# A graph kernel on one core: more tiles counted on TensorE, and another schedule of its node stages

### Which function is being tuned?

```python
def _rgcn_conv(x, src, dst, edge_type, edge_weight, W, root, bias):   # twice, N = 6250 nodes, E = 100000 edges
    xj = x[src]
    m = 0
    for r in range(4):
        m = m + (edge_type == r)[:, None] * (xj @ W[r])
    return segment_sum(m * edge_weight[:, None], dst, N) + x @ root + bias

h = maximum(layernorm(x), 0)
x = x + rgcn(relu(rgcn(h, W1, root1, b1)), W2, root2, b2)
h = maximum(layernorm(x), 0)
x = x + conv(h, ...)        # a third layer over the same edges: y = h @ W_l1, gather y[src],
                            # products with edge values, segment sum over dst, linear
```

### What does the change do?

The head has 8 bodies (128 tiles) in each relational layer and the rounds are 41. It is counted in 11 batches, six of 12 slots and five of 16. The stage of pair 0, the first pair of blocks, is number 20 in place of 16; stages 16 to 19 start one body later than they would, and stages 20 to 23 follow each other after three slots. The number of stages is the same (24), and stage 23, with three blocks, still starts one slot after the last gathered supertile. `SWAP` is also the number after which the load of X for layer 2 is issued. The table copy of a layer-2 stage is at tick 8, and the zeroing of the third layer's sums is done in three parts at each of two late stages (before: in one part at each of six). Two buffers share memory with `HOT_KEY`.

```diff
-HEAD_BODIES = 7
+HEAD_BODIES = 8
 HEAD_TILES = HEAD_BODIES * BODY_TILES
-PHASES = ((4, 8, 2, 96), (3, 12, 4, 48), (2, 16, 3, 0))
-BATCH_SLOTS = 15
-BUILD_SLOTS = 8
-SUM_SLOTS = 6
-ADD_SLOTS = 8
+PHASES = ((4, 8, 4, 96), (3, 12, 4, 48), (2, 16, 3, 0))
+LENGTHS = (12,) * 6 + (16,) * 5
+ADD_SLOTS = 5
 LAST_ADD_SLOTS = 4
 HEAD_COLS = max(batch * R * width for width, batch, _, _ in PHASES)
 P_HEAD = 256
-SWAP = 16
+GAP = 16
+SWAP = 20
 
 
 
...
 LAST_BLOCKS = NODE_STS - LAST * PAIR
-ZERO_COLS = -(-PAIRS * PAIR_COLS // (LAST - SWAP - 1))
-ZEROS = STAGES + LAST - SWAP - 1
+ZERO_PARTS = 3
+ZERO_COLS = -(-PAIRS * PAIR_COLS // ((LAST - SWAP - 1) * ZERO_PARTS))
+ZEROS = STAGES + (LAST - SWAP - 1) * ZERO_PARTS
 OUT_STEPS = N // PAIR_COLS
 OUT_REST = N - OUT_STEPS * PAIR_COLS
 LAG = 26
...
+            yield m, sum(LENGTHS[:m]), width, batch, tile + turn * batch, done
             m, done = m + 1, done + batch
 
 
 BATCHES = sum(turns for _, _, turns, _ in PHASES)
-assert BATCHES * BATCH_SLOTS + LAST_ADD_SLOTS <= (FIRST_STAGE + SWAP) * BODY
+
+
+def build_slots(m):
+
+    return LENGTHS[m] // 2
+
+
+def sum_slots(m):
+
+    return LENGTHS[m] - build_slots(m) - 1
+
+
+def stage_slot(q):
+
+    if q < GAP:
+        return (FIRST_STAGE + q) * BODY + 1
+    if q < SWAP:
+        return (FIRST_STAGE + q + 1) * BODY + 1
+    return (FIRST_STAGE + LAST) * BODY + 1 - 3 * (LAST - q)
+
+
+def ready_round(q):
+
+    return FIRST_STAGE + q + (1 if GAP <= q < SWAP else 0)
+
+
+def tables_ahead(q):
+
+    return sum(stage_slot(k) + 8 <= stage_slot(q) + 1 for k in range(STAGES))
+
+
+def updates_ahead(q):
+
+    return sum(k <= q or stage_slot(k) + 1 < stage_slot(q) + 8 for k in range(STAGES))
+
+
+assert len(LENGTHS) == BATCHES and sum(LENGTHS) + LAST_ADD_SLOTS <= stage_slot(SWAP)
 assert FIRST_STAGE + LAST == ROUNDS
 
 
...
         TB = sb("TB", [P, 2, PAIR, F])
-        TB_LAST = sb("TB_LAST", [P, LAST_BLOCKS, F])
+        TB_LAST = HOT_KEY[:, :, :].rearrange("p k c -> p (k c)")[:, 0:LAST_BLOCKS * F].rearrange("p (c f) -> p c f", f=F)
...
         OH = sb("OH", [P, 2, ST_TILES, WINDOW])
-        GS = sb("GS", [P, 2, ST_TILES, F])
+        GS = HOT_KEY[:, :, :].rearrange("p k c -> p (k c)")[:, 0:2 * ST_TILES * F].rearrange(
+            "p (s v f) -> p s v f", s=2, v=ST_TILES)
 
         MSG = WORK[:, :, 0:ST_TILES, 0:2 * F].rearrange("p s v (h f) -> p s v h f", f=F)
         DOT = sb("DOT", [P, ST_TILES, 3, MUL])
...
                 for q in range(STAGES):
-                    tick = slot - ((FIRST_STAGE + q) * BODY + 1)
+                    tick = slot - stage_slot(q)
                     if 0 <= tick < ticks:
-                        stages(tick, q, pair_of(q), FIRST_STAGE + q, PAIR if q < LAST else LAST_BLOCKS,
+                        stages(tick, q, pair_of(q), ready_round(q), PAIR if q < LAST else LAST_BLOCKS,
                                SWAP < q < LAST)
 
             with e.If(nb > FAST_BODIES):
...
             nc.gpsimd.memset(BD[:, :, :], 0.0).then_inc(s_bdz, 1)
-            swapped = LAG + SWAP
+            swapped = LAG + GAP
             nc.gpsimd.iota(LEASTI[:, 0:swapped * BODY_TILES], [[1, swapped], [0, BODY_TILES]], base=2 - LAG,
                            channel_multiplier=0).then_inc(s_cstep, 1)
             nc.gpsimd.iota(LEASTI[:, swapped * BODY_TILES:], [[1, FAST_BODIES - swapped], [0, BODY_TILES]],
...
                     scale_and_shift(1, q, b * PAIR, blocks)
+                if late and tick in (3, 5, 7) and ready < GEN_BODIES:
+                    at = ((q - (SWAP + 1)) * ZERO_PARTS + (tick - 3) // 2) * ZERO_COLS
+                    nc.vector.memset(ACC[:, 0, at:at + ZERO_COLS], 0.0).then_inc(s_zero, 1)
                 if tick == 6 and ready < GEN_BODIES:
                     end = b * PAIR_COLS + blocks * P if q < LAST else NODES
                     nc.vector.memset(ACC[:, 1, b * PAIR_COLS:end], 0.0).then_inc(s_zero, 1)
-                    if late:
-                        nc.vector.memset(ACC[:, 0, ds((q - (SWAP + 1)) * ZERO_COLS, ZERO_COLS)], 0.0
-                                         ).then_inc(s_zero, 1)
                 if tick == 9:
                     v.wait_ge(r_mm[2], q + 1)
                     nc.vector.tensor_tensor(x1, x1, rows(B_ROOT), ALU.add).then_inc(r_ev[2], 1)
...
                     for m, start, width, batch, tile, done in batches():
-                        k = slot - start - BATCH_SLOTS
+                        k = slot - start - LENGTHS[m]
                         slots = ADD_SLOTS if m + 1 < BATCHES else LAST_ADD_SLOTS
                         if 0 <= k < slots:
                             add_head(share(k, slots, batch), slot, m, width, tile, done)
                         k = slot - start
-                        if 0 <= k < BUILD_SLOTS:
-                            for a in share(k, BUILD_SLOTS, batch):
+                        if 0 <= k < build_slots(m):
+                            for a in share(k, build_slots(m), batch):
                                 head_onehots(done + a, tile + a, width)
 
                 def head_onehots(count, t, width):
...
                     nc.scalar.activation(H[:, 0:wide], PS[:, B_TR, 0:wide], ACT.Copy).then_inc(ht_ready[2], 1)
-                if tick == 9:
+                if tick == 8:
...
                                 for half in range(2):
                                     act.wait_ge(h_pc[n], (done + a) * 2 + half + 5)
                                     nc.scalar.activation(slab[:, a, half * cols:(half + 1) * cols],
                                                          PS[:, B_PIECE[half], 0:cols], ACT.Copy).then_inc(h_ev[n], 1)
-                        if k == BUILD_SLOTS + SUM_SLOTS:
+                        if k == LENGTHS[m] - 1:
                             act.wait_ge(h_sum[n], m + 2)
...
 
-                    pe.wait_ge(t_ev[2], max(q, 1) if apart else q + 1)
+                    pe.wait_ge(t_ev[2], tables_ahead(q) + 1 if apart else q + 1)
...
 
-                    pe.wait_ge(x_ev, min(q + 3, STAGES + 1) if apart else q + 2)
+                    pe.wait_ge(x_ev, updates_ahead(q) + 1 if apart else q + 2)
...
                                 count_edges(done + a, HI * R * width // 2)
-                        elif BUILD_SLOTS <= k < BUILD_SLOTS + SUM_SLOTS:
-                            sum_rows(k - BUILD_SLOTS, batch, R * width, done)
-                        elif k == BUILD_SLOTS + SUM_SLOTS:
+                        elif build_slots(m) <= k < LENGTHS[m] - 1:
+                            sum_rows(k - build_slots(m), sum_slots(m), batch, R * width, done)
+                        elif k == LENGTHS[m] - 1:
                             head_product(m, batch, width)
 
                 def count_edges(count, half_cols):
...
 
-                def sum_rows(k, batch, group, done):
+                def sum_rows(k, slots, batch, group, done):
                     slab = ARENA[:, 0:batch * HI * group].rearrange("p (a c) -> p a c", a=batch)
                     if k == 0:
                         pe.wait_ge(h_ev[n], (done + batch) * 2 + 2)
                         if done:
                             pe.wait_ge(h_add[n], done)
-                    for hi in share(k, SUM_SLOTS, HI):
+                    for hi in share(k, slots, HI):
                         rows = X[:, hi, :] if n == 0 else ACC[:, 0, hi * P:(hi + 1) * P]
                         last = nc.tensor.matmul(PS[:, B_HEAD, 0:batch * group], rows,
                                                 slab[:, :, hi * group:(hi + 1) * group],
                                                 start=hi == 0, stop=hi == HI - 1)
-                    if k == SUM_SLOTS - 1:
+                    if k == slots - 1:
```

More of the change, by code:

```diff
@@ L108, in batches @@
         for turn in range(turns):
-            yield m, m * BATCH_SLOTS, width, batch, tile + turn * batch, done
+            yield m, sum(LENGTHS[:m]), width, batch, tile + turn * batch, done
             m, done = m + 1, done + batch
 BATCHES = sum(turns for _, _, turns, _ in PHASES)
-assert BATCHES * BATCH_SLOTS + LAST_ADD_SLOTS <= (FIRST_STAGE + SWAP) * BODY
+def build_slots(m):
[15 more added lines that the diff above has]
+assert len(LENGTHS) == BATCHES and sum(LENGTHS) + LAST_ADD_SLOTS <= stage_slot(SWAP)
 assert FIRST_STAGE + LAST == ROUNDS
```

### What does the profiler show before the change?

One profiled execution on the slowest core, in us unless ns is written; L12 is line 12 of the kernel. 1 busy time (PEld: TensorE's weight loads), 2 busy tenths in 40 slices (PEclk: granted clock), 3 DMA queues, 4 the chain that ended last, 5 costly groups with the idle time before them and its releaser, 6 DMA issues.

```text
span 2785.6 us, 49903 instructions
## 1 busy us (share of the span) xinstructions
PE 2248.1 (81%) x13973; PEld 1836.2 (66%) x13973; DVE 1662.6 (60%) x5874; ACT 924.6 (33%) x2613; POOL 2028.8 (73%) x2148
## 2 busy tenths in 40 slices
PE   2888778888767677888888866798888888999997
PEld 1667666777755566666777756576666666677676
DVE  6445555555433445444566655477777777777776
ACT  4222222222211222222333322244444444444443
POOL 2677777777777677777777777577777777777775
PEclk9999999999977899999999988699999999999998
DMA  8211111222232111111222222221111212112113
GB/s 222 65 53 53 53 54 55 60 60 60 59 109 59 49 53 53 53 54 53 58 59 61 59 61 58 50 57 57 56 57 57 57 56 57 57 57 57 56 57 86
DMA packets 111154, 174.49 MB, mean 63 GB/s; under 512 B 38666, under 2 KB 72280, under 8 KB 110922
## 3 DMA queue, kind: packets, MB, share of 16 engines
q0 software_dynamic: 69008, 143.28, 18.3%
q1 hardware_dynamic: 41994, 29.34, 3.7%
HBM read 159.43 MB, written 17.13 MB: 63 GB/s over the span
## 4 chain that ended last, share of the span: by engine, by line
POOL 40%; issue 30%; PE 13%; DMA 9%; DVE 5%; ACT 3%; DVEq 1%; POOLq 1%; ACTq 0%
POOL GT L649 39%; DMA GT<-table_h,STAGE 6%; PE PS L1509 5%; DMA GT<-table_y,STAGE 2%; PE PS L1393 2%; PE PS L1421 2%; PE PS L1475 1%; PE PS L1480 1%; PE PS L1375 1%; DVE OH L961 1%; ACT SS L1208 1%; DVE ACC L899 1%; ACT ARENA L1227 1%; DVE ARENA L1048 0%; DVE HOT_KEY L982 0%
## 5 line engine op out<-in xcount | busy, mean ns | idle before, releaser
L649 POOL DMA_INDIRECT GT<-table_h,STAGE x1344 | 1280.1, 952 | 449.0 <-issue 402.2
L649 POOL DMA_INDIRECT GT<-table_y,STAGE x784 | 739.7, 943 | 261.5 <-issue 228.6
L1393 PE MATMUL PS<-OH,GT 128*128 128x128 f32 x2688 | 566.8, 313 | 302.7 <-DMA GT<-table_h,STAGE 276.4
L1393 PEld LDWEIGHTS PS<-OH,GT 128*128 128x128 f32 x2688 | 420.7, 202 | 428.0 <-DMA GT<-table_h,STAGE 342.0
L899 DVE TENSOR_TENSOR ACC<-ACC,PS 128x32 f32 x1360 | 256.1, 188 | 587.7 <-PE PS L1375 423.6
L1208 ACT ACTIVATE SS<-PS 128x512 f32<-128x512 f32 x336 | 200.7, 597 | 1187.4 <-PE PS L1393 1187.4
L1509 PE MATMUL PS<-OH,ARENA 128*128 128x128 f32 x3136 | 443.8, 301 | 104.0 <-DVE ARENA L1051 104.0
L1509 PEld LDWEIGHTS PS<-OH,ARENA 128*128 128x128 f32 x3136 | 409.7, 211 | 131.6 <-DVE ARENA L1051 130.9
L1271 ACT ACTIVATE GS<-GT,V 128x128 f32<-128x128 f32 x784 | 299.0, 397 | 316.3 <-DMA GT<-table_y,STAGE 315.4
L1375 PE MATMUL PS<-SS,WREL 128*128 128x128 f32 x2704 | 391.5, 292 | 12.6 <-DVE ACC L899 8.4
L961 DVE TENSOR_SCALAR OH<-IOTA,V 128x128 f32<-128x128 f32 x1344 | 377.6, 360 | 26.0 <-PE PS L1393 21.5
(11 more groups left out here) (141 smaller groups left out, 1898.4 us busy)
## 6 DMA issues: line engine op xcount, KB each, us to landing
GT<-table_h,STAGE POOLq DMA_INDIRECT x1344, 2.5
GT<-table_y,STAGE POOLq DMA_INDIRECT x784, 2.5
basis_t<-in_basis SPq DMA_DIRECT2D x1, 4000.0 KB
ARENA<-basis_t SPq DMA_DIRECT2D x200, 20.0 KB
table_h<-ACC SPq DMA_DIRECT2D x23, 128.0 KB
table_y<-TB SPq DMA_DIRECT2D x23, 128.0 KB, 1.8
out_x<-X SPq DMA_DIRECT2D x1, 2944.0 KB
X<-in_x SPq DMA_DIRECT2D x3, 768.0 KB, 12.1
```

Of the source, the lines that this page charges most:

```text
L649: pool.indirect_dma_start(out=GT[:, s * ST_TILES + j, :], out_offset=None, in_=table, in_offset=IDX(ap=STAGE[:, s, j:j + 1], axis=0)).then ...
L1393: last = nc.tensor.matmul(PS[:, B_OUT + s % 2, j * P:(j + 1) * P], rows, OH[:, s % 2, j, :], start=True, stop=True)
```

### How long did it take before?

| what | before |
|---|---|
| time, median of 3 | 2793.94 us (2791.95 to 2794.23) |
| the profiled execution | 2787.45 us, its span 2785.6 us |
| GpSimd (POOL) busy | 2028.8 us, 73% |
| TensorE (PE) busy | 2248.1 us, 81% |
| VectorE (DVE) busy | 1662.6 us, 60% |
| ScalarE (ACT) busy | 924.6 us, 33% |
| share of the chain of waits | POOL 40%, issue 30%, PE 13%, DMA 9%, DVE 5%, ACT 3% |

### What did the forecast say?

The prediction took both relational layers to be bound by GpSimd issuing gathers at 1.25 us each. From 2794 us it took 40 for fewer gathers and added 2, 3 and 2 us of costs: 2761 us, range 2753 to 2774.

### What happened to the run time?

Faster: a run takes 0.76% less time than it did.

| | before | changed |
|---|---|---|
| time, median | 2792.94 us (2789.23 to 2794.23, 4 runs) | 2770.39 us (2765.18 to 2775.42, 4 runs) |
| ratio | | 0.9924, 95% interval 0.9911 to 0.9936 |
| the profiled execution; its span | 2787.45; 2785.6 us | 2765.18; 2763.4 us |

The kernel became 22.5 us faster. In four more runs beside experiments the changed kernel took 2766.51 us against 2786.65, a ratio of 0.9928 (0.9912 to 0.9945).

A forecast was written before the change was run, and what follows sets the result against it.

The forecast's parts named there:

- 32 gathers less, 40 us: Both relational layers: one body of 16 gathers fewer in each, 32 x 1.25 us, takes 40.0 us off the path.
- Denser counting, 2 us: Counting in both relational layers: TensorE up to 90% busy, still under GpSimd's pace; 2 us charged for slots falling short.
- The hole between the layers, 3 us: End of layer 1: X's reload shares DMA engines with the last gathers and table stores; the 12.4 us hole grows 3 us.
- The hole after layer 2, 2 us: End of layer 2: more stage ticks after the last gather, among them two more 0.95 us VectorE memsets, cost 2 us.
- The strongest way to end slower: Relational layers: TensorE becomes the pacing engine; 0.4 us a slot gives 2885 us, 0.15 about 2803 us; slower: chance 0.03.

### Why was the prediction right in its direction and too high in its gain?

The forecast was 2761 us, 33 us less; measured were 2770.39, 22.5 us less, within the range of 2753 to 2774. The sum had four terms. The largest was right, and the three costs, forecast at 7 us together, came to about 20.

**32 gathers less, 40 us: right.** This is the main cause of the measured outcome. GpSimd issues one gather after another at 1.25 us each in both relational layers, before and after. With the 128 tiles put into the kernel before, and the stages left alone, the kernel took 26.7 us less (2762.54 against 2789.21) and the gathered stretches were 17.4 and 10.1 us shorter. In the changed kernel they were 18.2 and 16.7 us shorter.

**Denser counting, 2 us: it was 5.** The two stretches should have shrunk by 20.0 us each (16 gathers of 1.25 us) and missed 1.8 and 3.3 us. The prediction expected single slots in which TensorE falls short, with its share at up to 90%. That isn't what happened: over 380 us of layer 1 TensorE's share rose from 81 to 84%, and GpSimd never stood more than the usual 0.3 us in either stretch. Its mean gather rose from 952 to 956 ns; 1,312 x 4 ns is 5.2 us, all of the 5.1. Batches of 12 slots alone, with no tile more, cost the kernel before 4.8 us (1.0009 to 1.0028) and raised the mean to 955 ns.

Every gather of the two layers can be sorted by what VectorE did during it, from the start and end times of the timeline (number of gathers, mean ns):

| VectorE meanwhile | before | changed |
|---|---|---|
| idle | 206, 941 | 216, 941 |
| work other than these one-hots | 491, 942 | 438, 942 |
| one-hots of the supertile | 428, 952 | 404, 953 |
| one-hots of the counting | 108, 949 | 134, 970 |
| both kinds | 111, 1,002 | 120, 1,015 |

The time above 941.5 ns sums to 12.0 us before and 17.3 us after, and 4.9 of the 5.3 us more are in the last two rows. There are 35 more such gathers, and each is longer as well; why they are longer is open. The timeline of the changed kernel shows one of the longest:

```profile
125.24 0.68 DVE L1019 TENSOR_SCALAR HOT_KEY<-IOTA,HKEY,V 128x784 f32<-128x784 f32 x1
125.56 1.18 POOL L686 DMA_INDIRECT GT<-table_h,STAGE  x1 [0.30 <-issue]
125.84 1.11 DVE L998 TENSOR_SCALAR OH<-IOTA,V 128x128 f32<-128x128 f32 x4
```

That the two engines meet at a port is argued and not shown. The Trainium skill, on the page "SBUF — State Buffer", section "SBUF: two separate sides", says that VectorE in a two-port mode keeps GpSimd from writing descriptors. By that rule the traces agree in their direction only: the gathers beside the one-hots are the long ones, by up to 0.07 us in the mean, and no run here shows the mode in which the one-hots ran.

**The hole between the layers, 3 us: it was 8.5, the term that was mis-sized most.** A hole is the time from the start of a layer's last gather to that of the next layer's first. The prediction named the load of X beside the last gathers as the cause, which is right, but took it for all of it. It also put the load about 15 us before the end of the layer. The load, 18.6 us to landing, started 5.3 us ahead of the last gather, which then took 8.9 us to land in place of 4.0. With the load started 35.5 us ahead of the last gather the hole was 5.1 us shorter (16.7 in place of 21.8). The Trainium skill, "DMA: Bandwidth & Descriptors", section "Queues, rings and completion order", says that each DMA engine takes turns among its queues a packet at a time; the trace, with the DMA share at 1.10 while the gathers were late, agrees that the small transfers get through, but late.

The other 3.4 us were missing from the sum. At three slots' distance the bias step of stage 22 falls into the first slot after the last gather, and VectorE and TensorE, which work in program order, do it ahead of the last sums. With stages 21 and 22 one slot earlier as well the hole was 14.3 us, 2.4 less. What stays above the 13.3 us of before is the clock: the last relational product took 1.17 us before, at a granted clock of 1.00, and 2.06 to 2.09 us in every kernel with the new stages, at 0.50. In the kernel that had only the tiles added it took 1.17 us and the hole was 14.0. What made the clock fall earlier is open. In the changed kernel it already stood at 0.50 from 885 to 890 us, while TensorE, waiting for the late gather, was busy 1.3 of 5 us; with the early load it was 1.00 in the same stretch and 0.50 at the product all the same.

**The hole after layer 2, 2 us: it was 6.0, and 7.4 in a second profile.** The prediction gave one reason, two more memsets of 0.95 us after the last gather. There were three more (four in place of one). The 2 us were right for them, but they are not the whole term. In the first profile three groups of matmuls on the chain took 2.69 us, in the second 4.15 us, and the runs below had times like the second, so they compare with its 31.2 us. With all six memsets ahead of the last gather the hole was 29.2 us, 2.0 less. With stages 21 and 22 a slot earlier it was 29.2 as well, against 31.1 without. With both it was 27.1, so the two gains add up. These 1.9 us of the stage distance were missing from the sum, and so were the 3.3 us that stay over the 23.8 of before. The old stages in 12-slot batches, where the last product also took 2.06 us (1.14 before), had a hole of 25.0 us; the 1.2 us between 23.8 and 25.0 thus go with the clock. The 2.1 us between 25.0 and 27.1 are what the new place of stage 20 costs: its products and its addition to X, 2.5 us in the chain of waits, stand ahead of the last sums, where the old stages have only such products. This last step is read from the chains; no run moved the addition alone.

**The strongest way to end slower** was TensorE as the pacing engine. It did not come up in the changed kernel. With all batches at 12 slots, 128 tiles and the stages as before, GpSimd waited 4.2 us once for staged indices, and layer 2's gathers took 6.6 us more than in the change. The change avoids that with its longer batches and later stages. But the 16-slot batches need the late, close stages, whose holes cost 14.5 us, 13.0 of it more than in the kernel that had only the tiles added. That one came out faster by about 0.2% (0.9903 against 0.9924 and 0.9928), though the intervals overlap.

### What carries over to other kernels?

When one engine's issue rate is the bound, count the instructions that a change takes from it, and then look at each barrier: a schedule that was packed closer before a barrier shows up behind it, because engines do what is due in program order, the unfinished early stages first. A bulk load tied to a stage number moves with it; keep it away from the last small transfers that a barrier waits for (5 us here, for one line). Before two short stretches are compared, compare the time of one and the same group of matmuls in both: two profiles of the changed kernel differed by 1.4 us in one hole through TensorE's clock alone. Without that the gain of 2.0 us from the moved memsets would read as 0.6, and two cures that add up would seem to mask each other.

### What did the runs show of the hardware that had not been expected?

A gather's time on GpSimd depends on which instruction VectorE runs meanwhile. It was 941 ns beside an idle VectorE, 942 ns beside most of its work, and 1,015 ns beside one-hots of both kinds. Spread over 1,312 gathers, denser counting is worth 5 us although no wait for it appears in any view. And a bulk load of 18.6 us does not slow the issue of the gathers at all (0.30 us idle between them throughout); only their landing suffers. So its cost shows at the next barrier: in the kernel before, with the load 96 us ahead of the barrier, a slow landing of 7.3 us delayed no gather. Last, the same relational product took 1.17 us at one layer end and 2.06 us at another, at granted clocks of 1.00 and 0.50, each time after a wait for the layer's last gather.
